# An early-fusion block on one core: a new order of the steps that stand between the text tree and the turns over token chunks

## The chip, the core and the metric

The kernel runs on one core of a Trainium2 chip. The metric is the device time of one execution in microseconds (us). Three runs of the kernel before took 368.16, 370.26 and 368.32 us; their median is 368.32 us.

## The reference

The input is a batch of 64 pairs of an image (128 x 128) and 32 text symbols. Three parts follow one another.

- **Image tokens.** A two-level Haar transform of the image gives seven maps. Each is resized to 8 x 8, and the seven values at each of the 64 places are multiplied by a 7 x 64 matrix. That makes 64 tokens of 64 numbers.
- **Text tokens.** Each of 2048 structures is a binary tree with 8 leaves and 7 inner nodes. Leaves are normed rows of a table. At each node the operator's row and the two children go through one matrix and a layer norm: `h = layer_norm(concat(op, left, right) @ W + b)`. The roots are looked up for the 32 symbols of each pair.
- **The block.** On the 96 tokens of each pair: a layer norm; attention in a window of three tokens at distances 1, 2 and 3 (`softmax(q . k) @ v`, a mean over the three distances, a projection), added to the tokens; then a layer norm, a router that picks 2 of 8 experts by its logits, and `y = sum over experts of w_e * (gelu(xn @ W1[e] + b1[e]) @ W2[e] + b2[e])`, added to the tokens again.

## The kernel before, in words

The tokens lie as 48 columns of 128 rows in the tile `hall`. Four columns form a **chunk**; there are 12 chunks (k = 0 to 11), the first 8 from the images.

The program has one instruction stream for each engine, written out by hand: `sync` (SP), `gpsimd` (POOL), `scalar` (ACT), `tensor` (PE) and `vector` (DVE). Nothing reorders them. Where an engine needs another's result, it waits on a semaphore, and all that is written behind the wait on that engine waits too.

Each stream has two stretches.

- **The tree**, `tree(s)` for s = 0 to 10. The 2048 trees are worked in 8 groups of 256. Level 1 of group s is in step s, level 2 of group s-1 in the same step, level 3 of group s-2. For a level, TensorE multiplies (`level1`, `level2`, `level3`), ScalarE squares the result (`square`, L668), VectorE sums the squares (`sums`, L1272), GpSimd takes the inverse root (`root_of`, L467 and L469), VectorE scales (`scaled(g, 0)` and `scaled(g, 1)`, L1280), TensorE transposes (`turn1`, L966; `turn2`, L977), and ScalarE copies the transpose out of PSUM (`save_zt`, L675 and L677). The roots are scaled by ScalarE (`scale_fin`, L685) and finished by GpSimd (`finish`). From step 2 on, steps also hold work on chunks: their first norm (`stats1`, `norm1`, `z1_`), its transpose (`transpose1`), and the projection to keys and values (`project(n, ...)`, copied out by `save_uv`, L744).
- **The turns**, `turn(k)` for k = 2 to 14. Turn k holds for chunk k the attention: `scores(k)` (DVE L380 and L1345 and five small ones), `exponents(k)` (ACT L792), `attend(k)` (DVE L1366 to L1379 and two products L385), `last_values(k)` (POOL L385) and `add_values(k)`, nine matmuls that sum the nine weighted values in PSUM. Then `stats2(k)` adds that sum to `hall` and takes the statistics of the second norm (DVE L1390 to L1396), `norm2` (POOL) and `z2_` (ACT L771) norm it, `transpose2` (PE L1076) and `save_z2T` (ACT L796) turn it, `logits` (PE), `top2`, `chosen` and `weights` (DVE) choose the experts. The experts of chunk k-2 are in the same turn: `hidden` and `experts` (PE), `gelu` (ACT L779), `save_y2T`, `turned`, `weigh`, `summed`, `combine`.

Chunks 0 and 1 have their attention and their second norm before the turns, between the tree's last steps. That is the place of the change. The matmuls all go through the helper at L852, so a line number alone does not tell them apart in the profile; the tiles that they read do: `tab` level 1, `z1T` level 2, `z2Tt` level 3, `zT` the projection, `z2T` with `wrg` the router's logits, `z2T` with `w1g` the experts' hidden layer, and `img,cst` with 256 columns `add_values`. A matmul of 32-bit numbers is two records in the trace, so the nine of `add_values` are 18.

The waits that matter around the change:

- `level2(7)` waits for `save_zt(7, 0)` and for `scaled(6, 1)`, since both use the same PSUM bank;
- `turn2(7)` waits for `scaled(7, 1)` and for `scale_fin(6)`; `level3(7)` for `save_zt(7, 1)`;
- `transpose2(0)` waits for `z2_(0)`, and `attend(1)` for `exponents(1)`;
- the first `gelu` loads another function table on ScalarE ahead of itself, and that load waits for `hidden(0, 0)`;
- `weights(0)` waits for `gap(0)` on ScalarE.

## Time and profile before

| quantity | value |
|---|---|
| median of three runs | 368.32 us |
| the profiled execution's own time | 370.55 us |
| its span | 368.7 us |
| granted TensorE clock over the span | 0.921 of full |
| TensorE busy | 315.5 us, 86% |
| VectorE busy | 233.3 us, 63% |
| GpSimd busy | 212.1 us, 58% |
| ScalarE busy | 197.5 us, 54% |
| chain that ended last, by engine | PE 46%, POOL 16%, ACT 12%, DVE 11%, issue 10%, DMA 4% |

The table is read in this order. The busy shares tell which engine is full on average; the chain tells which one the end waited for at each moment. The profiled execution took 2.23 us more than the median of the runs, and 1.85 us of its time lie outside the span. A step of the tree takes 10 to 14 us in its later part (TensorE starts the level-1 work of four consecutive steps at 58.2, 72.2, 82.1 and 95.5 us). A turn takes some 21 us (`add_values` starts at 187.26 and at 208.49 us in two consecutive turns). The tree's step 7 begins on TensorE at 95.5 us, and the first instruction of the turns' experts stands at 136.0 us.

### The profile page before, as it was taken

What the parts mean: (1) busy time and instruction counts of PE and PEld (TensorE: products, weight loads), DVE (VectorE), ACT (ScalarE), POOL (GpSimd) and SP (SyncE); (2) the same over time, 40 slices, a digit from 0 to 9 for tenths busy, and PEclk for the clock granted to TensorE, in tenths of its full rate; (3) what the DMA queues carried; (4) which work ended last, traced back from release to release, by engine and by line L of the source; (5) the groups of instructions that cost most, each with busy time, mean ns of one, the idle gap of its engine ahead of it and who ended that gap; (6) DMA issues with size and microseconds to landing.
All of it is one profiled execution on the core that took longest, in us unless ns stands there. A gap on an engine that the chain in (4) does not pass through costs nothing.

```text
span 368.7 us, 6939 instructions
## 1 busy us (share of the span) xinstructions
PE 315.5 (86%) x2394; PEld 186.9 (51%) x2394; DVE 233.3 (63%) x815; ACT 197.5 (54%) x424; POOL 212.1 (58%) x272
## 2 busy tenths in 40 slices
PE   7968998998967779999887888889999979799880
PEld 3366886686856534536352534535363626263220
DVE  3245533547536668696868788666969696961621
ACT  1423446465524247575648576674939372728450
POOL 3005468758953463676959586792938383816233
PEclk9899989598695589999999999989999999999998
DMA  6994311300000000001000000100000000000000
GB/s 216 425 414 154 111 71 51 114 9 9 2 8 9 0 7 11 0 0 27 4 19 12 15 14 7 24 0 14 4 14 3 14 0 15 2 14 1 17 14 14
DMA packets 7235, 17.13 MB, mean 46 GB/s; under 512 B 3360, under 2 KB 5152, under 8 KB 6560
## 3 DMA queue, kind: packets, MB, share of 16 engines
q1 hardware_dynamic: 6544, 16.07, 12.2%
q0 software_dynamic: 512, 0.53, 0.7%
q8 instruction: 19, 0.31, 0.4%
q10 hardware_dynamic: 144, 0.09, 0.1%
q14 instruction: 16, 0.13, 0.1%
HBM read 14.52 MB, written 2.16 MB: 45 GB/s over the span
## 4 chain that ended last, share of the span: by engine, by line
PE 46%; POOL 16%; ACT 12%; DVE 11%; issue 10%; DMA 4%; SPq 0%; POOLq 0%; DVEq 0%; ACTq 0%
PE PS L852 41%; POOL rt L469 4%; ACT img L779 4%; PE PS L1112 3%; POOL hall L514 3%; POOL r L534 3%; DMA img<-in_img 3%; ACT zall L756 2%; ACT img L771 2%; POOL plast L380 1%; POOL rt L467 1%; DVE dm L1407 1%; DVE st L1393 1%; DVE img L385 1%; POOL nm L531 1%
## 5 line engine op out<-in xcount | busy, mean ns | idle before, releaser
L852 PE MATMUL PS<-z2T,w1g 64*128 64x512 f32 x192 | 54.4, 644 | 16.3 <-ACT img L779 16.2
L779 ACT ACTIVATE img<-PS,wts 128x512 f32<-128x512 f32 x96 | 60.3, 679 | 9.7 <-PE PS L852 9.1
L852 PE MATMUL PS<-img,cst 128*128 128x256 f32 (+1 forms) x248 | 57.0, 449 | 0.6 <-DMA img<-in_img 0.6
L852 PE MATMUL PS<-img,wts 128*64 128x512 f32 x192 | 53.3, 634 | 4.6 <-DVE img L1439 4.6
L852 PEld LDWEIGHTS PS<-img,cst 128*128 128x128 f32 (+1 forms) x248 | 42.1, 186 | 15.9 <-issue 8.4
L787 ACT ACTIVATE img<-PS,wts 128x512 f32<-128x512 f32 x48 | 32.8, 683 | 18.9 <-PE PS L852 18.8
L380 POOL TENSOR_TENSOR plast<-reg,zall 128x768 f32<-128x768 f32 x12 | 21.7, 1812 | 34.5 <-DVE wf L1429 34.5
L1439 DVE TENSOR_TENSOR img<-PS,wf 128x512 f32<-128x512 f32 x48 | 32.9, 685 | 11.7 <-PE PS L1112 11.5
L852 PE MATMUL PS<-tab,reg 128*128 128x64 bf16 x768 | 31.8, 203 | 2.3 <-issue 2.3
L852 PEld LDWEIGHTS PS<-tab,reg 128*128 128x128 bf16 x768 | 30.4, 105 | 6.5 <-issue 6.5
L1112 PE MATMUL PS<-cst,img 128*128 128x128 f32 x192 | 30.9, 284 | 3.0 <-ACT img L787 3.0
L1112 PEld LDWEIGHTS PS<-cst,img 128*128 128x128 f32 x192 | 20.7, 140 | 24.5 <-issue 15.0
L467 POOL TENSOR_SCALAR rt<-ss 128x8 f32<-128x8 f32 (+2 forms) x24 | 7.2, 300 | 43.9 <-DVE ss L1272 42.9
L1272 DVE TENSOR_REDUCE ss<-sq 128x8 f32<-128x512 f32 (+2 forms) x24 | 10.8, 454 | 33.4 <-ACT sq L668 33.4
L744 ACT COPY reg<-PS 128x384 f32<-128x384 f32 x48 | 20.6, 482 | 18.9 <-PE PS L852 18.0
L852 PEld LDWEIGHTS PS<-z2T,w1g 64*128 64x128 f32 x192 | 15.3, 187 | 30.5 <-ACT img L779 22.6
L469 POOL TENSOR_TENSOR rt<-rt,nh 128x8 f32<-128x8 f32 (+2 forms) x24 | 29.1, 1211 | 2.0
L852 PEld LDWEIGHTS PS<-img,wts 128*64 128x64 f32 x192 | 9.6, 136 | 37.7 <-issue 23.6
L852 PE MATMUL PS<-opab,reg 128*128 128x64 bf16 x224 | 27.6, 209 | 0.0
L852 PE MATMUL PS<-mv,zT 64*128 64x384 f32 x96 | 27.3, 632 | 0.2
L668 ACT ACTIVATE sq<-PS 128x512 f32<-128x512 f32 (+2 forms) x24 | 10.1, 419 | 32.4 <-PE PS L852 32.4
L531 POOL TENSOR_SCALAR nm<-mm 128x4 f32<-128x4 f32 x24 | 9.1, 378 | 31.0 <-DVE mm L1396 28.0
(143 smaller groups left out, 612.8 us busy)
## 6 DMA issues: line engine op xcount, KB each, us to landing
reg<-idrows SPq DMA_DIRECT2D x8, 960.0 KB, 7.0
img<-in_img SPq DMA_DIRECT2D x4, 1024.0 KB, 7.9
out<-hall SPq DMA_DIRECT2D x24, 64.0 KB, 2.0
wts<-in_wts SPq DMA_DIRECT2D x1, 1391.0 KB, 17.3
roots<-fin SPq DMA_DIRECT2D x8, 64.0 KB, 1.6
tbl<-in_tbl SPq DMA_DIRECT2D x1, 289.0 KB, 2.9
hall<-roots,tok POOLq DMA_INDIRECT x16, 2.6
idi<-in_ids SPq DMA_DIRECT2D x1, 120.0 KB, 2.7
```

The source lines that it names most:

```text
L380: return eng.tensor_tensor(out, u, window(D, zall, k * CH, i, 0), ALU.mult)
L467: t = n_pw.add(pool.tensor_scalar(out, var, scale, add, ALU.mult, ALU.add))
L469: pool.tensor_tensor(out, out, nh[:, 0:n], ALU.pow).then_inc(done, 1)
L514: pool.indirect_dma_start(out=hall[:, IMG_T + j, :], out_offset=None, in_=x["roots"], in_offset=bass.IndirectOffsetOnAxis(ap=tok[:, j:j + ...
L531: n_pw.add(pool.tensor_scalar(nm[:, :], mm[:, :, 0], -1.0, None, ALU.mult))
L534: t = n_pw.add(pool.tensor_tensor(r[:, :], r[:, :], nh[:, 0:CH], ALU.pow))
L744: act.copy(uv[:, bass.ds(slot(chunk_of(n) * CH) + t, 1), :], PS[:, uv_banks(n)[t % 2], 0:2 * ND * D].unsqueeze(1)).then_inc(uv_saved, 1)
L779: act.activation(hT[:, e % NHT, :, :], PS[:, 2 + e % 2, :].rearrange("p (t n) -> p t n", t=CH), ACT.Gelu, bias=b1[:, e:e + 1]).then_inc(h_ ...
L787: act.activation(y2T[:, q % 2, :], PS[:, 4 + q % 2, :], ACT.Identity, bias=b2c[:, q:q + 1]).then_inc(y2T_saved, 1)
L852: return pe.matmul(out, lhsT, rhs, start=start, stop=stop, skip_group_check=True)
L1112: i = pe.transpose(PS[:, 4 + q % 2, P * t:P * t + P], y2T[:, q % 2, P * t:P * t + P], ident[:, :])
L1439: dve.tensor_tensor(split(ybuf[:, q, :]), split(PS[:, 4 + q % 2, :]), w, ALU.mult).then_inc(y_saved, 1)
```

## The change

The change writes another order for the instructions behind the tree's step 7 on four engines. The number and size of the instructions stay the same.

- **TensorE.** Step 8 of the tree is written out. `project(4, (0, 1))` now stands ahead of `level2(7)`, and `project(4, (2, 3))` right behind it. `transpose2(0)`, `turn2(6)`, `level3(6)` and `logits(0)` follow. `add_values(1)` moves from behind step 9 to ahead of it.
- **ScalarE.** `z2_(0)` moves out of step 7 to behind `save_uv(4, (2, 3))`, and with it `scale_fin(5)`; `exponents(1)` stands ahead of `save_z2T(0)`.
- **VectorE.** `scores(1)` moves into step 7, ahead of `scaled(6, 1)`; `attend(1)` moves ahead of `scaled(7, 1)`, `sums(6, 2)` and `top2(0)`.
- **GpSimd.** `last_values(1)` moves ahead of `root_of(6, 2)`.
- **A bank.** `add_values(1)` writes PSUM bank 4 instead of bank 6. The router's logits of chunk 1 stay in bank 6. One wait is added: the first matmuls of `experts(0, 0)` wait until `stats2(1)` has read bank 4.

```diff
--- before.py
+++ after.py
@@ -368,6 +368,10 @@
 
         def sum_bank(k):
 
+            return (3, 4)[k] if k < 2 else 6
+
+        def logit_bank(k):
+
             return 3 if k == 0 else 6
 
         def products(i):
@@ -500,6 +504,8 @@
                     root_of(s - 1, 1)
                 if 2 <= s < 7:
                     norm1(s - 2)
+                if s == 8:
+                    last_values(1)
                 if 2 <= s <= 9:
                     root_of(s - 2, 2)
                 if 3 <= s < 7:
@@ -608,7 +614,6 @@
             last_products(1)
             tree(7)
             tree(8)
-            last_values(1)
             bias(4)
             tree(9)
             pool.wait_ge(wf_ready, 1)
@@ -708,20 +713,12 @@
                     exponents(0)
                 if 1 <= s <= 8:
                     square(s - 1, 1)
-                if s == 8:
-                    save_z2T(0)
                 if first:
                     save_uv(s - 3, (0, 1))
-                if s == 8:
-                    save_uv(4, (0, 1))
                 if 2 <= s <= 9:
                     square(s - 2, 2)
                 if first:
                     save_uv(s - 3, (2, 3))
-                if s == 7:
-                    z2_(0)
-                if s == 8:
-                    save_uv(4, (2, 3))
                 if s == 0:
                     act.wait_ge(yt_done, 1)
                     act.copy(yt[:, :, :], PS[0:D, 3, :].rearrange("p (i n) -> p i n", i=4)).then_inc(yt_saved, 1)
@@ -836,9 +833,18 @@
                     save_uv(k + 3, (2, 3))
 
 
-            for s in range(9):
+            for s in range(8):
                 tree(s)
+            save_zt(7, 0)
+            save_uv(4, (0, 1))
+            square(7, 1)
+            save_uv(4, (2, 3))
+            z2_(0)
+            scale_fin(5)
             exponents(1)
+            save_z2T(0)
+            save_zt(6, 1)
+            square(6, 2)
             tree(9)
             gap(0)
             tree(10)
@@ -1025,17 +1031,10 @@
                     level2(s - 1)
                 if first:
                     project(s - 3, (0, 1))
-                if s == 8:
-                    transpose2(0)
-                    project(4, (0, 1))
                 if 2 <= s <= 9:
                     level3(s - 2)
                 if first:
                     project(s - 3, (2, 3))
-                if s == 8:
-                    pe.wait_ge(wg_ready, 1)
-                    logits(0)
-                    project(4, (2, 3))
                 if s == 0:
                     columns_turned()
                 if s == 1:
@@ -1080,7 +1079,7 @@
 
                 pe.wait_ge(z2T_ready, k + 1)
                 for t in range(CH):
-                    o = PS[:, sum_bank(k), LOG + NE * t:LOG + NE * t + NE]
+                    o = PS[:, logit_bank(k), LOG + NE * t:LOG + NE * t + NE]
                     i = mm(o, z2T[0:D, k % 2, t, :], wrg[0:D, :], True, True)
                 i.then_inc(lg_done, 1)
 
@@ -1099,6 +1098,8 @@
                     hidden(k, q + 1)
                 if not (k == 0 and q < 2):
                     pe.wait_ge(y_saved, k * (NE // 2) + q - 1)
+                if k == 0 and q == 0:
+                    pe.wait_ge(var2, 2)
                 for s in range(2):
                     e = 2 * q + s
                     i = mm(PS[D * s:D * s + D, 4 + q % 2, :], w2[:, e, :],
@@ -1164,10 +1165,19 @@
 
             columns_transformed()
             pe.wait_ge(tab_ready, 1)
-            for s in range(9):
+            for s in range(8):
                 tree(s)
+            turn1(7)
+            project(4, (0, 1))
+            level2(7)
+            project(4, (2, 3))
+            transpose2(0)
+            turn2(6)
+            level3(6)
+            pe.wait_ge(wg_ready, 1)
+            logits(0)
+            add_values(1)
             tree(9)
-            add_values(1)
             pe.wait_ge(lg_used, 1)
             pe.wait_ge(uv_saved, 5 * CH)
             hidden(0, 0)
@@ -1298,6 +1308,8 @@
                     scaled(s, 0)
                 if 2 <= s <= 9:
                     sums(s - 2, 2)
+                if s == 7:
+                    scores(1)
                 if 1 <= s <= 8:
                     scaled(s - 1, 1)
                 if s < 6:
@@ -1398,7 +1410,7 @@
 
             def top2(k):
                 dve.wait_ge(lg_done, k + 1)
-                dve.tensor_tensor(rl[:, :, :], PS[:, sum_bank(k), LOG:LOG + CH * NE].rearrange("p (t e) -> p t e", e=NE),
+                dve.tensor_tensor(rl[:, :, :], PS[:, logit_bank(k), LOG:LOG + CH * NE].rearrange("p (t e) -> p t e", e=NE),
                                   br[:, :].unsqueeze(1).to_broadcast([P, CH, NE]), ALU.add).then_inc(lg_used, 1)
                 apart(dve, lg_used, k + 1)
                 for t_ in range(CH):
@@ -1451,10 +1463,11 @@
             tree(6)
             attend(0)
             tree(7)
-            scores(1)
-            tree(8)
+            sums(7, 1)
+            attend(1)
+            scaled(7, 1)
+            sums(6, 2)
             top2(0)
-            attend(1)
             chosen()
             tree(9)
             weights(0)
```

On ScalarE, the stretch from the end of step 7 to `exponents(1)`. `img<-hall,nm,r` is `z2_(0)`, `fin` is `scale_fin(5)`, `z1T` and `z2Tt` are the copies `save_zt`, `z2T` is `save_z2T(0)`, `reg` is `save_uv`, `PS<-lg` is `exponents(1)`. Before:

```order
L771 ACTIVATE img<-hall,nm,r 128x128 x4
L685 ACTIVATE fin<-PS,rt 128x64 x2
L675 COPY z1T<-PS 128x512
L677 COPY z2Tt<-PS 128x256
L668 ACTIVATE sq<-PS 128x256
L796 COPY z2T<-PS 128x512
L744 COPY reg<-PS 128x384 x2
L668 ACTIVATE sq<-PS 128x128
L744 COPY reg<-PS 128x384 x2
L792 ACTIVATE PS<-lg 128x36
```

Now:

```order
L680 COPY z1T<-PS 128x512
L741 COPY reg<-PS 128x384 x2
L673 ACTIVATE sq<-PS 128x256
L741 COPY reg<-PS 128x384 x2
L768 ACTIVATE img<-hall,nm,r 128x128 x4
L690 ACTIVATE fin<-PS,rt 128x64 x2
L789 ACTIVATE PS<-lg 128x36
L793 COPY z2T<-PS 128x512
L682 COPY z2Tt<-PS 128x256
L673 ACTIVATE sq<-PS 128x128
```

`z2_(0)` stood first and now stands behind both halves of `save_uv` and behind the square of level 2 (`sq<-PS 128x256`). The other copy, `save_zt(6, 1)`, went from ahead of that square to behind `save_z2T(0)`.

On VectorE, the end of step 7. `z<-PS,rt 128x256` is `scaled(6, 1)`, the seven rows from `img<-reg,zall` to `lg<-lg,PS` are `scores(1)`, `ss<-sq 128x4` is `sums(7, 1)`. Before:

```order
L1272 TENSOR_REDUCE ss<-sq 128x2
L1280 TENSOR_TENSOR z<-PS,rt 128x256
L380 TENSOR_TENSOR img<-reg,zall 128x768
L1345 TENSOR_REDUCE lg<-img 128x12
L380 TENSOR_TENSOR img<-reg,zall 128x768
L1345 TENSOR_REDUCE lg<-img 128x12
L1348 TENSOR_REDUCE lg<-plast 128x12
L1355 TENSOR_REDUCE PS<-lg 128x12
L1357 TENSOR_TENSOR lg<-lg,PS 128x36
L1272 TENSOR_REDUCE ss<-sq 128x4
L1272 TENSOR_REDUCE ss<-sq 128x2
```

Now:

```order
L1282 TENSOR_REDUCE ss<-sq 128x2
L384 TENSOR_TENSOR img<-reg,zall 128x768
L1357 TENSOR_REDUCE lg<-img 128x12
L384 TENSOR_TENSOR img<-reg,zall 128x768
L1357 TENSOR_REDUCE lg<-img 128x12
L1360 TENSOR_REDUCE lg<-plast 128x12
L1367 TENSOR_REDUCE PS<-lg 128x12
L1369 TENSOR_TENSOR lg<-lg,PS 128x36
L1290 TENSOR_TENSOR z<-PS,rt 128x256
L1282 TENSOR_REDUCE ss<-sq 128x4
L1378 TENSOR_SCALAR den<-PS 128x36
```

`scaled(6, 1)` went from ahead of all of `scores(1)` to behind it, and `attend(1)` (`den<-PS` begins it) follows `sums(7, 1)` at once.

On TensorE, from `turn1(7)` (`cst,z 128x128 x4`) to the first `hidden` (`z2T,w1g`). Before:

```order
L966 MATMUL PS<-cst,z 128x128 x4
L977 MATMUL PS<-cst,z 128x128 x2
L852 MATMUL PS<-wg,z1T 128x64
...
L1076 MATMUL PS<-cst,img 128x128 x4
L852 MATMUL PS<-mv,zT 128x384 x2
...
L852 MATMUL PS<-wrg,z2T 128x8 x4
L852 MATMUL PS<-mv,zT 128x384 x2
L977 MATMUL PS<-cst,z 128x128 x2
...
L852 MATMUL PS<-img,cst 128x256 x9
L852 MATMUL PS<-z2T,w1g 128x512 x4
```

Now:

```order
L972 MATMUL PS<-cst,z 128x128 x4
L858 MATMUL PS<-mv,zT 128x384 x2
L858 MATMUL PS<-wg,z1T 128x64
...
L858 MATMUL PS<-mv,zT 128x384 x2
L1075 MATMUL PS<-cst,img 128x128 x4
L983 MATMUL PS<-cst,z 128x128 x2
...
L858 MATMUL PS<-wrg,z2T 128x8 x4
L858 MATMUL PS<-img,cst 128x256 x9
L983 MATMUL PS<-cst,z 128x128 x2
...
L858 MATMUL PS<-z2T,w1g 128x512 x4
```

`cst,z 128x128 x2` is `turn2`: of group 6 it went from ahead of level 2 to behind `transpose2(0)` (`cst,img 128x128 x4`); of group 7 it now stands behind `add_values(1)` (`img,cst 128x256 x9`).

## Rows read from the trace of the kernel before

**Rows 1.** Page: busy time, its share of the span, instructions of each engine.
```profile
PE 315.5 (86%) x2394; PEld 186.9 (51%) x2394; DVE 233.3 (63%) x815; ACT 197.5 (54%) x424; POOL 212.1 (58%) x272
```

**Rows 2.** Chain of waits, 84 to 175 us: start, length, work (one merged piece).
```profile
144.50 6.17 PE PS L852 x26
```

**Rows 3.** Timeline of TensorE: start, length, line, output and inputs, [idle before, releaser].
```profile
101.23 4.05 PE L852 MATMUL PS<-img,cst 128*128 128x256 f32 x18
...
106.88 0.64 PE L966 MATMUL PS<-cst,z 128*128 128x128 f32 x4
112.58 0.66 PE L977 MATMUL PS<-cst,z 128*128 128x128 f32 x2 [5.06 <-ACT fin L685]
113.03 0.62 PE L852 MATMUL PS<-wg,z1T 128*128 128x64 f32 x2
...
115.33 1.09 PE L1076 MATMUL PS<-cst,img 128*128 128x128 f32 x4
116.36 1.65 PE L852 MATMUL PS<-mv,zT 64*128 64x384 f32 x4
...
119.25 1.66 PE L852 MATMUL PS<-wrg,z2T 64*128 64x8 f32 x7
...
124.19 0.66 PE L977 MATMUL PS<-cst,z 128*128 128x128 f32 x2 [1.58 <-ACT fin L685]
125.31 0.69 PE L852 MATMUL PS<-wg,z2Tt 128*128 128x64 f32 x2 [0.46 <-ACT z2Tt L677]
...
126.50 5.70 PE L852 MATMUL PS<-img,cst 128*128 128x256 f32 x18
...
135.97 1.57 PE L852 MATMUL PS<-z2T,w1g 64*128 64x512 f32 x4 [2.70 <-ACT img L779]
```

**Rows 4.** Timeline of VectorE, 107 to 133 us.
```profile
107.32 0.58 DVE L1272 TENSOR_REDUCE ss<-sq 128x4 f32<-128x256 f32 x2
110.86 0.42 DVE L1280 TENSOR_TENSOR z<-PS,rt 128x256 f32<-128x256 f32 x1 [2.96 <-POOL rt L469]
111.20 0.99 DVE L380 TENSOR_TENSOR img<-reg,zall 128x768 f32<-128x768 f32 x1
...
116.54 0.41 DVE L1272 TENSOR_REDUCE ss<-sq 128x4 f32<-128x256 f32 x1
...
123.64 0.20 DVE L1366 TENSOR_SCALAR den<-PS 128x36 f32<-128x36 f32 x1 [1.62 <-ACT PS L792]
...
128.67 0.27 DVE L1272 TENSOR_REDUCE ss<-sq 128x2 f32<-128x128 f32 x1
...
129.45 0.19 DVE L1429 TENSOR_TENSOR wf<-se 128x32 f32<-128x32 f32 x1
132.34 0.42 DVE L1390 TENSOR_TENSOR hall<-hall,PS 128x256 f32<-128x256 f32 x1 [2.70 <-PE PS L852]
```

**Rows 5.** Timeline of ScalarE, 109 to 134 us.
```profile
109.50 1.65 ACT L771 ACTIVATE img<-hall,nm,r 128x128 f32<-128x128 f32 x4 [2.13 <-POOL nm L536]
...
118.04 0.86 ACT L744 COPY reg<-PS 128x384 f32<-128x384 f32 x2 [0.99 <-PE PS L852]
...
126.73 0.28 ACT L668 ACTIVATE sq<-PS 128x128 f32<-128x128 f32 x1 [1.47 <-PE PS L852]
...
130.04 0.52 ACT L685 ACTIVATE fin<-PS,rt 128x64 f32<-128x64 f32 x2 [2.94 <-POOL rt L469]
133.35 1.28 ACT L779 ACT_TABLE_LOAD   x1 [2.79 <-PE PS L852]
```

**Rows 6.** Timeline of GpSimd: its products for `add_values(1)`.
```profile
125.55 1.48 POOL L385 TENSOR_TENSOR img<-at,reg 128x768 f32<-128x768 f32 x1 [4.54 <-DVE PS L1379]
```

**Rows 7.** Stretches: ends and length, busy time (instructions) per engine, granted clock PEclk, DMA.
```profile
107.50:126.50 19.00, 11.89 (x57) 8.77 (x57) 10.34 (x28) 6.89 (x19) 7.70 (x15) 0.54 0.02 4
126.50:132.10 5.60, 5.60 (x21) 4.44 (x19) 3.00 (x18) 0.89 (x4) 4.80 (x7) 0.72 0.05 12
...
136.00:140.00 4.00, 4.00 (x11) 1.19 (x12) 3.79 (x14) 3.23 (x8) 1.51 (x4) 0.57 0.07 16
```

## The prediction

> **What bounds the kernel now.** I read the page's busy shares first: TensorE is busy for 86% of the span, the others for 54% to 63% [rows 1]. Then the chain: a piece of 6.17 us of TensorE alone, without a wait, ends at 150.67 us [rows 2]. TensorE had worked without a gap since 135.97 us, where the experts' work begins [rows 3]. So whatever the change does before 135.97 us reaches the end by one number: when that matmul starts, which waits for the first two `gelu`. What stands in the way of them is the ramp from 107 to 136 us, and there TensorE is not full: 11.89 of 19.00 us up to 126.5, at a granted clock of 0.54, mostly the lower level of 1.2 GHz [rows 7]. The rows to see are the waits of 5.06 us (`turn2(6)` for `scale_fin(5)`), 1.58 and 0.46 us (`turn2(7)`, `level3(7)`), and 2.70 us (for `gelu`) [rows 3].
>
> **The change, part by part.** No instruction is added or dropped, so the sum is made of start times in the profiled execution (370.55 us). I follow the new order from 107 us on. A duration "from start to start" is the difference of two rows.
>
> 1. *TensorE runs on, then waits for VectorE.* `turn1(7)` ends at 107.5 as before [rows 3]. `project(4, (0, 1))` follows at full clock, about half of its 1.65 us, to 108.3. `level2(7)` cannot follow: it waits for `scaled(6, 1)`, which used to stand ahead of `scores(1)` and now stands behind. `scores(1)` can start when the sums end, at 107.9; from start to start it takes 116.54 - 111.20 = 5.34 us; `scaled(6, 1)` another 0.42 [rows 4]. That gives 113.65, against 113.03 before: **+0.6 us**, and the wait of 5 us has only changed its releaser. The inverse root that `scaled(6, 1)` waited for (110.86) is hidden under `scores(1)`; without that cover it would cost nothing until 113.2.
> 2. *ScalarE becomes the next wait.* It stands in `square(7, 1)` until `level2(7)` is through, and `z2_(0)`, done by 111.15 before, is now queued behind it and behind `save_uv(4, (2, 3))`. `level2(7)` takes 2.30 us (113.03 to 115.33), so the projection starts at 115.95; from its start to the end of the pair of copies it took 118.90 - 116.36 = 2.54 [rows 3, 5]; so 118.5. `z2_(0)` takes 1.65 [rows 5]: 120.1. TensorE has been idle from 117.6, for 2.5 us; `transpose2(0)` starts 4.8 us later than before.
> 3. *To `add_values(1)`.* `transpose2(0)` 1.03 (115.33 to 116.36); `turn2(6)` and its copy 1.12 (124.19 to 125.31); `level3(6)` 1.19 (125.31 to 126.50) and a little more for the copy that now waits its turn behind `save_z2T(0)`, 0.1; `logits(0)` 1.5 of its 1.66 before the next can start [rows 3]. That gives 125.1, against 126.50: **1.4 us earlier**. Its operands are there: `attend(1)` starts once `exponents(1)` has followed `z2_(0)` and `scale_fin(5)`, at 120.7, and `last_values(1)` ends 127.03 - 123.64 = 3.39 us behind its start, at 124.1, or 124.4 if the `finish(5)` and root ahead of it hold it up [rows 4, 6].
> 4. *`add_values(1)` itself.* At the upper level of the clock it takes 4.05 us, in the row of before 5.70, since the clock rose within it (0.72 of full over the stretch) [rows 3, 7]. From 4.05 and 18 records, one is 0.22 us at 2.4 GHz and 0.44 at 1.2; 5.7 us is 7.5 slow and 10.5 fast ones, so the clock rose 3.3 us in, at 129.8. The unknown is when it rises now. All fast: 4.05. All slow: 7.9. I take the same moment as before, 129.8, since what TensorE does ahead of it is as thin as before: 10.6 slow and 7.4 fast, 6.3 us, to **131.4**. That lies between 5.7, if the rise comes as long after its start as before, and 7.9.
> 5. *The end of the tree is laid bare.* Before, `turn2(7)` and `level3(7)` stood ahead of `add_values(1)`, and what follows from them ran beside it on other engines. Now it runs behind it. From `turn2(7)`: transpose and copy 1.12 at the lower clock; `level3(7)` to its square 1.42 (125.31 to 126.73); square 0.28; `sums(7, 2)` 0.3; the root and its way to ScalarE 1.1 (128.94 to 130.04); `scale_fin(7)` 0.52; the table load 1.28 and two `gelu`, together 2.62 (133.35 to 135.97) [rows 3 to 5]. The sum is 7.4 us; with TensorE's part at the upper clock about 0.85 less, 6.5. So the experts start at 131.4 + 6.5 = 137.9, against 135.97: **+1.9 us**. The wait was for the table and `gelu` alone (2.70 us) and is now 3.9 us for all of it.
> 6. *VectorE's own path.* `weights(0)` waits for `gap(0)`, which stands behind `square(7, 2)`. From the start of `sums(7, 2)` to the end of `weights(0)` were 129.64 - 128.67 = 0.97 us, with no wait in it [rows 4]. So `stats2(1)` starts at 131.4 + 0.9 + 0.8 + 0.3 + 1.0 = 134.4, against 132.34: **+2.1 us**. The added wait of `experts(0, 0)` for `stats2(1)` is over at 136.1, ahead of 137.9: nothing. The other bank: nothing either, since both orders leave one writer at a time.
> 7. *The clock behind it.* Between 136 and 140 us the clock was 0.57 [rows 7]: it had fallen behind the wait of 2.70 us. A wait of 3.9 us does not make that better. I price it at nothing, with 0 and 1.7 us (a repeat of the 4.00 us of that stretch at 0.57 instead of 1.00) as bounds.
>
> The sum is +1.9 to +2.1 us, so **+2.0**, on 370.55 in the profiled execution. The median of the runs shown lies 2.23 us below that execution; I carry the difference over to it: 368.32 + 2.0 = 370.3, and round up to 370.4 for step 7.
>
> The table load deserves a doubt. In the row it takes 1.28 us and the first `gelu` follows at once, but ScalarE had been idle for 2.79 us ahead of it [rows 5]; now it follows directly on `scale_fin(7)`. The Trainium skill ("ScalarE: Activation LUTs", What ACT_TABLE_LOAD costs) gives 1283 ns for the load and about 1380 ns more for a drain, for every switch. For the load this trace agrees; for the drain no row here shows it. By that page, as an estimate, the sum would be +3.4 instead of +2.0.
>
> **The rivals.** About 1%, 3.7 us, is what a measurement of this kernel can tell from no change.
>
> - *Slower: the clock stays down through `add_values(1)`.* For it: it was down from 112.6 to 129.8 in spite of 10 us of work without a gap, and the work ahead of `add_values(1)` now has a hole of 2.5 us more. Against it: `add_values` itself raised it before, in 3.3 us. Price: 7.9 instead of 6.3, +1.6; TensorE's part of step 5 at the lower clock, +0.85: +4.5 in all, 372.8. It decides when the rise comes later than 133 us.
> - *Slower: ScalarE's switch is longer behind work.* If the load can't start until the engine has run empty, up to half of the idle 2.79 us ahead of it in the row was cover: +1.4, hence 371.7, within 1%. The drain in the Trainium skill ("ScalarE: Activation LUTs", What ACT_TABLE_LOAD costs) would be this.
> - *Faster: the clock does not fall, or rises early.* With everything from 113.65 on at the upper level: `level2(7)` -1.15, projection -0.8, transposes and copies -0.65, `level3(6)` -0.6, logits -0.5, `add_values(1)` 4.05 for 6.3, -2.3: -6.0 in all, 364.3, which is -1.1%. Against it: the wait ahead of it is 5.3 us, and one of 5.06 let the clock fall.
> - *No change: the delay is absorbed.* If VectorE, and not TensorE, carries the turns, or if a gather of roots does, the ramp's +2.0 can be lost: 368.3. For it: the other engines are busy for up to 63%. Against it: no gap on TensorE from 135.97 to 150.67, and VectorE is late by as much.
> - *The order pays as it reads.* If `scores(1)` early makes `add_values(1)` start early and the rest follows, the gain is the 1.4 us of step 3: 366.9. Step 5 speaks against it.
>
> **How the numbers follow.** The forecast has 0.50; the clock down 0.17; the longer switch 0.08; the fast clock 0.07; absorbed 0.10; pays 0.08. The range goes from 366.5 (the order pays, with the scatter of one run) to 373.5 (the clock down and a part of step 7); outside are most of the fast clock and the sum of all bad bounds. Faster by over 1% (below 364.6) is the fast clock and nearly nothing else: 0.08. Slower by over 1% (above 372.0) is the clock down and the upper part of the forecast and of the switch: 0.22. Within 1%: 0.70.
>
> **What would show it.** Step 1: `level2(7)` released by VectorE's `scaled(6, 1)` at about 113.6. Step 2: `z2_(0)` near 118.5 and a wait of 2.5 us ahead of `transpose2(0)`, released by ScalarE. Step 3: `add_values(1)` starts near 125.1. Step 4: it takes 5.7 to 6.3 us. Step 5: the table load starts right behind `scale_fin(7)`, and the experts' second hidden layer at about 137.9. Step 6: `stats2(1)` near 134.4. I would be wrong if `scores(1)` ran much faster or slower beside GpSimd's norm, if the clock rose at another moment, or if a turn gave the two microseconds back.

## The result

The changed kernel took 374.87 us (median of 373.64, 375.25, 374.62 and 375.11), against 368.74 us for the kernel before. The ratio is 1.0167, with a 95% interval of 1.0124 to 1.021, so it is slower, by 1.2 to 2.1%. The forecast was 370.4 with a range of 366.5 to 373.5, and the measured time lies outside it.

That first sample of four turned out to be a high one. In two later samples the same kernel stood at 372.62 us (12 executions) against 370.19 (ratio 1.0038, 0.9998 to 1.0078, which does not exclude no change) and at 372.68 (7 executions) against 369.19 (1.0107, 1.0066 to 1.0147). Ratios, and the numbers pooled over samples, leave out the slow executions, those over 1.5% above the fastest of their kernel in the same sample, while the median given for a single sample has all of them. Pooled, the 21 executions of the changed kernel have a median of 372.68 us, and the 98 of the kernel before 369.44: **+3.2 us, 0.9%**.

The page of the changed kernel, busy time per engine (answers [rows 1]):

```profile
span 371.8 us, 6939 instructions
PE 313.8 (84%) x2394; PEld 187.7 (50%) x2394; DVE 234.3 (63%) x815; ACT 197.2 (53%) x424; POOL 213.0 (57%) x272
```

The work is the same; the span is 3.1 us longer (368.7 before), and the profiled execution's own time is 373.64 us for 370.55, 3.09 more. TensorE's timeline of the changed kernel, the rows that answer [rows 3] (start, length, line, output and inputs, idle time before and its releaser):

```profile
106.32 0.64 PE L972 MATMUL PS<-cst,z 128*128 128x128 f32 x4
106.88 0.92 PE L858 MATMUL PS<-mv,zT 64*128 64x384 f32 x4
113.60 0.66 PE L858 MATMUL PS<-wg,z1T 128*128 128x64 f32 x2 [5.80 <-DVE z L1290]
...
120.19 1.12 PE L1075 MATMUL PS<-cst,img 128*128 128x128 f32 x4 [2.48 <-ACT img L768]
...
122.25 0.69 PE L858 MATMUL PS<-wg,z2Tt 128*128 128x64 f32 x2 [0.52 <-ACT z2Tt L682]
...
125.36 6.74 PE L858 MATMUL PS<-img,cst 128*128 128x256 f32 x18
131.94 0.38 PE L983 MATMUL PS<-cst,z 128*128 128x128 f32 x2
...
133.51 1.13 PE L858 MATMUL PS<-z2T,w1g 64*128 64x512 f32 x4
138.47 2.08 PE L858 MATMUL PS<-z2T,w1g 64*128 64x512 f32 x4 [3.83 <-ACT img L776]
140.48 1.98 PE L858 MATMUL PS<-img,wts 128*64 128x512 f32 x4
142.39 1.12 PE L1075 MATMUL PS<-cst,img 128*128 128x128 f32 x4
...
150.13 4.15 PE L858 MATMUL PS<-img,cst 128*128 128x256 f32 x18
```

There the steps can be read one by one. `level2(7)` starts at 113.60, released by VectorE's scaling (forecast 113.65); `transpose2(0)` at 120.19 behind a wait of 2.48 us for ScalarE's `z2_(0)` (forecast 120.1 and 2.5); `add_values(1)` at 125.36 (125.1); the experts' second hidden layer at 138.47 behind 3.83 us for `gelu` (137.9 and 3.9). VectorE and ScalarE of the changed kernel, which answer [rows 4] and [rows 5]:

```profile
112.93 0.19 DVE L1369 TENSOR_TENSOR lg<-lg,PS 128x36 f32<-128x36 f32 x1
113.04 0.42 DVE L1290 TENSOR_TENSOR z<-PS,rt 128x256 f32<-128x256 f32 x1
116.58 0.42 DVE L1282 TENSOR_REDUCE ss<-sq 128x4 f32<-128x256 f32 x1 [3.12 <-ACT sq L673]
...
133.93 0.29 DVE L1282 TENSOR_REDUCE ss<-sq 128x2 f32<-128x128 f32 x1 [6.18 <-ACT sq L673]
...
134.73 0.19 DVE L1441 TENSOR_TENSOR wf<-se 128x32 f32<-128x32 f32 x1
134.95 0.42 DVE L1402 TENSOR_TENSOR hall<-hall,PS 128x256 f32<-128x256 f32 x1
```

```profile
118.48 1.65 ACT L768 ACTIVATE img<-hall,nm,r 128x128 f32<-128x128 f32 x4
120.03 0.51 ACT L690 ACTIVATE fin<-PS,rt 128x64 f32<-128x64 f32 x2
...
135.32 0.52 ACT L690 ACTIVATE fin<-PS,rt 128x64 f32<-128x64 f32 x2 [1.33 <-POOL rt L473]
135.86 1.28 ACT L776 ACT_TABLE_LOAD   x1
137.15 1.27 ACT L776 ACTIVATE img<-PS,wts 128x512 f32<-128x512 f32 x2
```

`scaled(6, 1)` runs at once behind `scores(1)`. `sums(7, 2)` waits 6.18 us for the square of level 3, and `stats2(1)` (`hall<-hall,PS`) starts at 134.95 behind `weights(0)`, where the forecast had 134.4. The table's load follows 0.02 us behind `scale_fin(7)`.

What the forecast priced at nothing is in the stretches (ends and length, busy time and instructions of PE, PEld, DVE, ACT, POOL, granted clock, DMA), which answer [rows 7]:

```profile
126.50:132.10 5.60, 5.60 (x19) 4.48 (x17) 1.18 (x10) 0.00 (x0) 0.81 (x2) 0.63 0.05 12
132.10:136.00 3.90, 2.08 (x15) 0.98 (x12) 1.83 (x11) 1.41 (x6) 1.61 (x3) 1.00 0.00 0
136.00:140.00 4.00, 1.53 (x4) 0.51 (x4) 3.83 (x9) 2.58 (x4) 3.68 (x6) 0.68 0.00 0
140.00:144.00 4.00, 4.00 (x12) 1.51 (x12) 3.73 (x16) 3.77 (x9) 1.29 (x5) 0.50 0.07 16
```

In the trace of before the clock fell behind the wait of 2.70 us and was up again at 140 us. There the stretch behind 140 us and the start of `add_values(2)` are:

```profile
140.00:144.00 4.00, 4.00 (x24) 2.07 (x23) 3.20 (x10) 2.68 (x5) 3.14 (x5) 1.00 0.02 6
```

```profile
146.50 4.15 PE L852 MATMUL PS<-img,cst 128*128 128x256 f32 x18
```

Here, behind the wait of 3.83 us, it is at the lower level (0.50, 1.2 GHz) for the whole stretch to 144 us, and TensorE, which is full there, works through the experts of chunk 0 more slowly: from the second hidden layer to `add_values(2)` it took 11.7 us (138.47 to 150.13), against 10.5 before (135.97 to 146.50). No wait stands in either stretch, and the same matmuls take longer: 2.08 us for 1.57 at H, 1.12 for 0.91 in the transposes.

### The profile page after: what moved, and what is told of

It is laid out like the page before. It is cut to its first block, busy times and chain, and to the rows that moved or that the text cites. A ratio compares the mean times of both kernels' runs of the same rounds, so it can differ in the third digit from the quotient of the medians.

```text
span 371.8 us, 6939 instructions
## 1 busy us (share of the span) xinstructions
PE 313.8 (84%) x2394; PEld 187.7 (50%) x2394; DVE 234.3 (63%) x815; ACT 197.2 (53%) x424; POOL 213.0 (57%) x272
## 4 chain that ended last, share of the span: by engine, by line
PE 45%; POOL 17%; DVE 14%; ACT 12%; issue 9%; DMA 1%; POOLq 0%; DVEq 0%; SPq 0%; ACTq 0%
PE PS L858 41%; POOL rt L473 4%; ACT img L776 4%; POOL hall L520 3%; PE PS L1113 3%; POOL r L540 3%; POOL plast L384 2%; ACT img L768 2%; DVE img L384 1%; ACT zall L753 1%; DVE lg L1357 1%; DVE img L1451 1%; ACT zall L638 1%; DVE dm L1419 1%; DVE st L1405 1%
## 5 line engine op out<-in xcount | busy, mean ns | idle before, releaser
L858 PE MATMUL PS<-img,cst 128*128 128x256 f32 (+1 forms) x248 | 57.8, 450 | 0.0
L1451 DVE TENSOR_TENSOR img<-PS,wf 128x512 f32<-128x512 f32 x48 | 32.9, 686 | 11.7 <-PE PS L1113 11.5
L1113 PE MATMUL PS<-cst,img 128*128 128x128 f32 x192 | 30.9, 284 | 3.0 <-ACT img L784 3.0
L1113 PEld LDWEIGHTS PS<-cst,img 128*128 128x128 f32 x192 | 20.7, 140 | 24.5 <-issue 15.0
L858 PEld LDWEIGHTS PS<-tab,reg 128*128 128x128 bf16 x768 | 31.3, 107 | 3.6 <-issue 3.5
L473 POOL TENSOR_TENSOR rt<-rt,nh 128x8 f32<-128x8 f32 (+2 forms) x24 | 29.1, 1211 | 2.0
L540 POOL TENSOR_TENSOR r<-r,nh 128x4 f32<-128x4 f32 x24 | 25.7, 1069 | 2.0
L858 PE MATMUL PS<-opab,reg 128*128 128x64 bf16 x224 | 26.7, 204 | 0.0
L858 PE MATMUL PS<-mv,zT 64*128 64x384 f32 x96 | 25.0, 583 | 0.2
```

The source lines that it names most:

```text
L473: pool.tensor_tensor(out, out, nh[:, 0:n], ALU.pow).then_inc(done, 1)
L540: t = n_pw.add(pool.tensor_tensor(r[:, :], r[:, :], nh[:, 0:CH], ALU.pow))
L858: return pe.matmul(out, lhsT, rhs, start=start, stop=stop, skip_group_check=True)
L1113: i = pe.transpose(PS[:, 4 + q % 2, P * t:P * t + P], y2T[:, q % 2, P * t:P * t + P], ident[:, :])
L1451: dve.tensor_tensor(split(ybuf[:, q, :]), split(PS[:, 4 + q % 2, :]), w, ALU.mult).then_inc(y_saved, 1)
```

## The experiments

TensorE's order up to `turn1(7)` is the same in all kernels, but it starts anywhere between 103.2 and 108.5 us: the granted clock up to 103 us was 0.93 in the trace with the earliest start and 0.82 in that with the latest. So I measure in each trace from the start of `turn1(7)`: to the start of `add_values(1)`, to the experts' second hidden layer (H), and to the start of `add_values(2)`, behind which the kernels no longer differ by much: from there to the end of the span all 17 traces take 221.7 to 222.3 us. The fillers of b_fill to d_fill are explained further down. All in us:

| kernel | to `add_values(1)` | to H | to `add_values(2)` | median, before beside it | ratio (95%) |
|---|---|---|---|---|---|
| before | 19.6 | 29.1 | 39.6 | | |
| before_again | 20.4 | 29.9 | 40.5 | 369.61, 369.44 | 0.9999 (0.997 to 1.0028) |
| the change | 19.0 | 32.2 | 43.8 | 374.87, 368.74 | 1.0167 (1.0124 to 1.021) |
| after_again | 18.3 | 30.9 | 42.4 | 372.62, 370.19 | 1.0038 (0.9998 to 1.0078) |
| after_third | 18.3 | 31.0 | 42.4 | 372.68, 369.19 | 1.0107 (1.0066 to 1.0147) |
| a_scale | 16.1 | 28.1 | 39.3 | 368.11, 369.44 | 0.9983 (0.9945 to 1.0021) |
| a_zfirst | 16.5 | 29.2 | 40.7 | 366.51, 369.44 | 0.9881 (0.982 to 0.9941) |
| a_two | 12.4 | 24.6 | 36.0 | 366.78, 370.19 | 0.9898 (0.9864 to 0.9932) |
| a_tree9 | 22.5 | 33.0 | 42.9 | 371.81, 369.44 | 1.0066 (1.0037 to 1.0094) |
| a_latefin | 19.1 | 31.1 | 42.7 | 371.27, 368.95 | 1.0063 (1.0028 to 1.0098) |
| a_tail | 19.1 | 30.7 | 42.0 | 371.15, 369.19 | 1.0055 (1.0018 to 1.0092) |
| b_fill | 16.6 | 25.2 | 34.5 | 363.89, 370.19 | 0.9825 (0.9771 to 0.988) |
| b_fill2 | 16.6 | 24.5 | 34.5 | 364.40, 368.95 | 0.9881 (0.9842 to 0.992) |
| a_fill | 17.9 | 31.6 | 40.7 | 369.14, 370.19 | 0.994 (0.9899 to 0.998) |
| a_fill2 | 15.1 | 27.1 | 37.6 | 366.10, 368.95 | 0.9918 (0.9892 to 0.9944) |
| c_fill | 13.5 | 24.6 | 37.8 | 367.64, 368.95 | 0.9953 (0.9925 to 0.9982) |
| d_fill | 13.5 | 24.6 | 35.9 | 364.71, 369.19 | 0.9886 (0.9838 to 0.9935) |

**Both kernels again.** No edit.

> The kernel before once more, unchanged, for more executions and a second trace. Theory A (the clock): the profiled execution of before at 370.55 us is a slow one of its kind, because the granted clock dipped between 240 and 247 us; the others, at 368.2 to 369.2, have a granted clock above 0.921 over the span, by some 0.005 to 0.01. Theory B (the order alone): the clock is the same in all and the 2 us lie in waits.

> The changed kernel once more, unchanged. Theory A (waits of the new order, made larger by the granted clock): the median stays 4 to 6 us above before, and from turn1(7) to add_values(2) a second trace takes 43 to 45 us, against 39.6 in the trace of before. Rival (the first four runs were an unlucky draw of the clock): the median comes down to 2 to 3 us above before, as in the prediction.

> The changed kernel a third time. Theory A (the order costs 2 to 3 us at the clock that executions usually get; the first sample of four was a low draw of the clock, 0.910): 2 to 3 us above before by the medians, and executions at a clock near 0.91 lie near 375 us. Rival (the first sample is typical): 5 to 6 us above.

For before_again, theory A holds in the level: executions at 0.921 to 0.922 took 370.3 to 370.5 us, those at 0.930 from 368.2 to 369.4. It does not hold in the place. The trace of its execution of 368.22 us has the same dip as the trace of before (0.76 from 240 to 247 us in both), and its span is 2.3 us shorter because `turn1(7)` starts 3.2 us earlier, of which the stretch behind takes 0.8 back. For after_again the rival came true and theory A failed: the median is 2.4 us above before, and `add_values(2)` comes 42.4 us behind `turn1(7)`, not 43 to 45. after_third was expected with that in mind, and its theory A holds in the main: 3.5 us above before by the medians, a little over its 2 to 3, far from the rival's 5 to 6, and an execution at 0.910 took 374.72 us.

The kernel before scatters from 366.7 to 373.0 us over the 98 executions, and the time follows the granted clock of the execution (correlation -0.76). Its executions below 0.9155 of full clock have a median of 371.9 us, those from there to 0.9265 of 369.9, those above of 368.3. For the changed kernel the three are 374.7, 372.7 and, with two executions only, 369.1. At like clock the change costs 2.8 and 2.7 us (0.9 at the high end). The first four executions had 0.919, 0.910, 0.910 and 0.910, the 17 others mostly 0.923. So the 6.1 us of the first sample were the order's 2.7 to 3.2 and a low draw of the clock. Why just those four drew it stays open: the only trace among them is of the fastest.

**The wait for VectorE, undone alone** (a_scale).

```diff
+                if 1 <= s <= 8:
+                    scaled(s - 1, 1)
                 if s == 7:
                     scores(1)
-                if 1 <= s <= 8:
-                    scaled(s - 1, 1)
```

> The changed kernel with scaled(6, 1) ahead of scores(1) on VectorE, as before. Theory A: level2(7) starts when the inverse root is there, near 111.3 instead of 113.6, all behind it follows 2.3 us earlier, and the time falls by 2.3 us, to 372.6. Rival (the clock): no more than 1 us, since the wait ahead of level2(7) is still 3 us long and the clock falls as before.

**The wait for ScalarE, undone alone** (a_zfirst), and both (a_two).

```diff
             save_uv(4, (0, 1))
+            z2_(0)
+            scale_fin(5)
             square(7, 1)
             save_uv(4, (2, 3))
-            z2_(0)
-            scale_fin(5)
```

> The changed kernel with z2_(0) and scale_fin(5) ahead of square(7, 1) on ScalarE. Theory A (waits in a queue set the ramp): the wait of 2.48 us ahead of transpose2(0) goes, add_values(1) starts 2.3 to 2.5 us earlier (near 122.9 in the profile), and the time falls by 2.5 us against the changed kernel, to 372.4; more, down to 370.5, if the clock rises earlier too. Rival (only the clock counts): the time stays within 1 us of the changed kernel, because add_values(1) then runs longer at the lower clock.

> The changed kernel with both z2_(0) and scale_fin(5) ahead of square(7, 1), and scaled(6, 1) ahead of scores(1). Theory A: both waits on TensorE shrink, that ahead of level2(7) to 3.4 us and that ahead of transpose2(0) to nothing; add_values(1) starts 2.2 us earlier than with scaled(6, 1) alone moved, and the time falls to 365 to 366 us, faster than before. Rival: another wait takes the place (operands of add_values(1), or the switch of the function table), and no more than 1 us is gained on the kernel with one of them.

TensorE's timeline of a_scale, a_zfirst and a_two, the row of `level2(7)` or of `transpose2(0)` and that of `add_values(1)`:

```profile
108.07 0.41 PE L858 MATMUL PS<-wg,z1T 128*128 128x64 f32 x2 [3.43 <-DVE z L1290]
...
119.23 5.70 PE L858 MATMUL PS<-img,cst 128*128 128x256 f32 x18
```

```profile
117.74 1.11 PE L1075 MATMUL PS<-cst,img 128*128 128x128 f32 x4
...
122.92 6.35 PE L858 MATMUL PS<-img,cst 128*128 128x256 f32 x18
```

```profile
113.09 0.41 PE L858 MATMUL PS<-wg,z1T 128*128 128x64 f32 x2 [3.08 <-DVE z L1290]
...
119.04 0.43 PE L858 MATMUL PS<-wg,z2Tt 128*128 128x64 f32 x2 [1.58 <-ACT z2Tt L682]
...
120.94 5.84 PE L858 MATMUL PS<-img,cst 128*128 128x256 f32 x18
133.15 2.08 PE L858 MATMUL PS<-z2T,w1g 64*128 64x512 f32 x4 [3.83 <-ACT img L776]
```

With the scaling first, the wait ahead of level 2 falls from 5.80 to 3.43 us, and `add_values(2)` comes 3.1 to 4.5 us earlier in the trace than in the three of the change; by the ratio the change's loss is gone (0.9983). With the norm first, there is no wait ahead of the transposes any more, and `add_values(2)` comes 1.7 to 3.1 us earlier. Both fit theory A's waits. The times that it gave, 372.6 and 372.4, were missed by 4.5 and 5.9 us, because they were counted from 374.87, the high first sample. a_zfirst's ratio of 0.9881 is not a gain over before that can be trusted. It rests on four executions with clocks of 0.934 to 0.962, while two others at 0.922 to 0.923 took 370.41 and 370.63 us, where the changed kernel takes 372.7 and the kernel before 369.9. Its trace says the same: 40.7 us to `add_values(2)`, against 39.6 and 40.5 before. So this move gives back most of the loss, and no more is shown. With both moves, `add_values(1)` starts 12.4 us behind `turn1(7)` instead of 18.3 to 19.0, and the time is 1.0% below before. At 366.78 us it is still 0.8 above what was expected (365 to 366): a new wait of 1.58 us ahead of `level3(6)` took the place, and the wait of 3.83 us for `gelu` is still whole.

**The tree's end ahead of `add_values(1)` again** (a_tree9).

```diff
+            tree(9)
             add_values(1)
-            tree(9)
```

> The changed kernel with tree(9) ahead of add_values(1) on TensorE, as before. Theory A: the end of the tree is no longer laid bare, but turn2(7) then waits for scale_fin(6) until 126.3 and add_values(1) starts near 128.7 instead of 125.4; the two nearly cancel, so the time changes by -1 to +1 us. Rival (step 5 of the prediction is the whole cost): it falls by 2 us or more.

The wait for `gelu` is 2.70 us again, but `turn2(7)` now waits for `scale_fin(6)`, and `add_values(1)` starts 22.5 us in:

```profile
126.37 0.66 PE L983 MATMUL PS<-cst,z 128*128 128x128 f32 x2 [1.02 <-ACT fin L690]
127.49 0.69 PE L858 MATMUL PS<-wg,z2Tt 128*128 128x64 f32 x2 [0.46 <-ACT z2Tt L682]
...
128.68 6.74 PE L858 MATMUL PS<-img,cst 128*128 128x256 f32 x18
...
139.18 1.13 PE L858 MATMUL PS<-z2T,w1g 64*128 64x512 f32 x4 [2.70 <-ACT img L776]
```

In the trace H is 0.8 to 2.0 us later than in those of the change. The median lies 3.1 us below the first sample, but only 0.9 below the pooled 372.68, and at like clock (0.9155 to 0.9265) the two take 372.6 and 372.7 us. So the rival, a gain of 2 us or more, falls. Step 5 is a real cost, but where the ramp is late already, either order of the two pays about the same.

**The tree's end behind the first `gelu`** (a_latefin), **and the statistics of chunk 1 ahead of `weights(0)`** (a_tail: both).

```diff
 (ScalarE, turn 2)
                     gelu(k - 2, 1)
+                if k == 2:
+                    tree(10)
 (ScalarE, ahead of the turns)
             gap(0)
-            tree(10)
 (VectorE)
             chosen()
+            stats2(1)
             tree(9)
             weights(0)
-            stats2(1)
 (GpSimd)
+            norm2(1)
             tree(9)
             pool.wait_ge(wf_ready, 1)
             last_products(2)
-            norm2(1)
```

> The changed kernel with scale_fin(7) on ScalarE behind the first two gelu instead of ahead of the function table's load. Theory A (the end of the tree, laid bare, is queued ahead of gelu): the wait ahead of the experts' second hidden layer falls from 3.83 to 2.70 us and the time by about 1.1 us, or somewhat more with the clock. Rival (the load or the stores of the roots set it): no change, or a loss if finish(7) makes the roots' gather late.

> The changed kernel with scale_fin(7) behind the first two gelu, as in a_latefin, and with stats2(1) ahead of sums(7, 2) and weights(0) on VectorE and norm2(1) ahead of root_of(7, 2) and last_products(2) on GpSimd. Theory A (the second tail, through VectorE and GpSimd, takes over once the first is shortened): the waits of 0.39 and 0.49 us ahead of transpose2(1) and the hidden layer behind it go, z2_(1) starts at once behind scale_fin(7), and the time is 0.5 to 1.5 us below a_latefin's distance to before (+2.3). Rival (no tail counts): +2.3 or more.

In a_latefin the wait for `gelu` fell to 2.70 us as expected, and 0.9 of the 1.1 us came back as new waits, for `z2_(1)` and for the `gelu` queued behind it:

```profile
137.30 1.96 PE L859 MATMUL PS<-z2T,w1g 64*128 64x512 f32 x4 [2.70 <-ACT img L776]
...
141.48 0.66 PE L1076 MATMUL PS<-cst,img 128*128 128x128 f32 x4 [0.39 <-ACT img L768]
142.62 1.13 PE L859 MATMUL PS<-z2T,w1g 64*128 64x512 f32 x4 [0.49 <-ACT img L776]
```

In a_tail the first of these is gone and 0.31 us remain of the second, but a new wait of 0.41 us for VectorE's `weigh` stands ahead of `add_values(2)`. The trace shows 0.7 us less to `add_values(2)`, 0.4 of it ahead of H, where `add_values(1)` took 6.38 us for 6.78. The medians, +2.3 and +2.0 over before, can't tell it from nothing. The expected 0.5 to 1.5 us were not reached, and the run is inconclusive by the time.

**The clock by itself** (b_fill, b_fill2; a_fill, a_fill2). TensorE's waits are filled with matmuls whose result nobody reads; the first pair had too many of them for the changed kernel.

```diff
+            def fill(n, bank=4):
+                for _ in range(n):
+                    mm(PS[:, bank, 0:384], ident[:, :], wts[:, 1728:2112], True, True)
 (changed kernel)
             project(4, (0, 1))
+            fill(12)        8 in a_fill2
             level2(7)
             project(4, (2, 3))
+            fill(5)         3 in a_fill2
             transpose2(0)
...
             hidden(0, 0)
+            fill(8, 5)      5 in a_fill2
```

> The kernel before with its idle time filled in the same way: 11 such matmuls ahead of turn2(6), 3 ahead of turn2(7), 5 behind hidden(0, 0), for the waits of 5.06, 1.58 and 2.70 us. Theory A: the clock stays up, the time falls by 4 to 6 us against before. Rival (the clock is not set by these waits): no change within 1 us.

> The changed kernel with idle time of TensorE filled by matmuls whose results nobody reads: 12 behind project(4, (0, 1)), 5 ahead of transpose2(0), 8 behind hidden(0, 0), each 0.43 us at the upper clock, so they fit in the waits of 5.80, 2.48 and 3.83 us. Theory A (the clock makes the new waits larger): the clock stays up from 107 to 140 us, add_values(1) takes 4.05 us, the time falls by 6 us or more against the changed kernel, and what remains against the filled kernel before is the order's own waits, about +2.4 us. Rival (the order alone costs 5 us): the time falls less, and the distance to the filled kernel before stays 5 us.

> The filled kernel before with 7, 2 and 4 fillers (4.6, 1.3 and 2.6 us). Theory A: like its first trial or up to 1 us faster, near 363 us. Rival (what helped was not the clock): it comes back towards 370 as fillers are taken out.

> The filled changed kernel with fillers of the right number: the first trial showed 0.66 us for one at the upper clock, not 0.43, so 12, 5 and 8 were too many. Now 8, 3 and 5 (5.3, 2.0 and 3.3 us). Theory A (the clock is a large part, the order's own waits the rest): faster than the first trial by 1 to 2 us, and above the filled kernel before by 2.5 to 4 us, which is then the order's cost without the clock. Rival: no better than the first trial, the distance still 5 us.

A filler takes 0.66 us at the upper clock (16 records in 5.43 us), not the 0.43 that I took from a row with half as many input rows, so a_fill was held up by its own fillers and is no fair pair. A stretch and `add_values(1)` of b_fill2 and then of a_fill2:

```profile
107.50:126.50 19.00, 15.82 (x91) 10.51 (x89) 13.08 (x45) 7.69 (x23) 12.40 (x19) 1.00 0.03 7
```

```profile
121.65 4.15 PE L852 MATMUL PS<-img,cst 128*128 128x256 f32 x18 [0.49 <-DVE img L385]
```

```profile
107.50:126.50 19.00, 17.92 (x83) 12.01 (x82) 12.45 (x43) 6.41 (x19) 10.96 (x18) 0.91 0.02 4
```

```profile
122.14 5.61 PE L858 MATMUL PS<-img,cst 128*128 128x256 f32 x18
```

In that stretch the clock was 0.50 to 0.63 in the five traces of the two kernels unfilled, and is 1.00 and 0.91 here. The kernel before gains 1.2 to 1.8% by it; b_fill's ratio is the lowest of the study. The rival, that the clock is not set by these waits, falls. Of the times expected, b_fill's 4 to 6 us below before came out at 6.3, and b_fill2's 363 us at 364.40. a_fill's 6 us below the changed kernel was not reached: 369.14 us is 5.7 below the first sample and 3.5 below the pooled median.

The pair does not settle how much of the order's cost is the clock's. Theory A held that the clock makes that cost larger, so that filling would shrink the distance of the two kernels. In the traces the distance is 3.1 us filled (37.6 and 34.5) and 1.9 to 4.2 unfilled, by the medians 1.7 us filled (below the 2.5 to 4 expected) and 3.2 unfilled. But in a_fill2 the clock was not up throughout: `add_values(1)` took 5.61 us, against 4.15 in b_fill2, so 1.5 of the 3.1 us are the clock's and some 1.6 are left for the waits. The rows of the unfilled kernels have a part of it too: `add_values(1)` is 0.5 to 1.0 us longer in the three traces of the change than in the two of before, and the stretch from H to `add_values(2)` 0.9 to 1.2 us. What is shown: the order still costs about 1.7 us with most of the clock restored. What stays open: the exact share of the clock, since no changed kernel ran with it up throughout.

**A version from what was learnt** (c_fill, d_fill). Both moves of a_two, `exponents(1)` behind `save_zt(6, 1)`, `scale_fin(7)` as in a_latefin, and 4 fillers each ahead of `level2(7)` and behind `hidden(0, 0)`; d_fill adds the moves of a_tail.

> A new version from what the runs showed: the changed kernel with z2_(0) and scale_fin(5) ahead of square(7, 1), scaled(6, 1) ahead of scores(1), exponents(1) behind save_zt(6, 1), scale_fin(7) behind the first two gelu, and 4 fillers ahead of level2(7) and 4 behind hidden(0, 0). Theory A: the waits add up, so it is faster than the kernel with the two moves (366.8 on the same chip) by 2 to 4 us, 363 to 365, about the filled kernel before or better. Rival: the moves share one gain, and it stays at 366 or more.

> c_fill with the same move of stats2(1) and norm2(1). Theory A: the wait of 2.04 us ahead of transpose2(1) and the fall of the clock behind it go, so the time falls from 367.6 to 363.5 to 365, that is 1.1 to 1.5% below before. Rival (the wait of 2.42 us ahead of add_values(1) sets it all the same): no better than c_fill, 0.5% below before.

c_fill was a miss, and the rival's 366 or more came true; here is what its timeline shows:

```profile
117.78 5.84 PE L859 MATMUL PS<-img,cst 128*128 128x256 f32 x18 [2.42 <-DVE img L389]
...
128.87 1.13 PE L859 MATMUL PS<-z2T,w1g 64*128 64x512 f32 x4
...
133.05 0.66 PE L1076 MATMUL PS<-cst,img 128*128 128x128 f32 x4 [2.04 <-ACT img L768]
134.19 1.37 PE L859 MATMUL PS<-z2T,w1g 64*128 64x512 f32 x4 [0.49 <-ACT img L776]
```

It reaches H as early as b_fill2 (24.6 and 24.5 us) and then waits 2.04 us for `z2_(1)`, whose statistics are queued behind `weights(0)` and whose norm is queued behind `last_products(2)`; the clock falls behind that wait (0.70 from 136 to 140 us). With that queue mended, d_fill has waits of 1.25 and 0.49 us in the place and a clock of 1.00 there. The row of the first:

```profile
131.28 0.66 PE L1076 MATMUL PS<-cst,img 128*128 128x128 f32 x4 [1.25 <-ACT img L768]
```

The time is 364.71 us, within the expected 363.5 to 365, ratio 0.9886. The trace reaches `add_values(2)` 1.9 us earlier than c_fill's (35.9 for 37.8), while the intervals of the two ratios just overlap. So the trace shows the second tail, which a_tail could not show in the time, once TensorE is early enough to meet it. Both beat the two kernels of the case; b_fill, with no instruction of the kernel before moved, does it as well.

## Why the prediction was wrong

Point by point, by its own steps:

1. *`level2(7)` behind `scores(1)`*: right, 113.60 for 113.65. GpSimd's norm ran beside the products and was slowed (its small second operation took 0.95 us), which cost nothing, since the root was still ready ahead of the end of `scores(1)`. The +0.6 us of the step is within the scatter of the traces, though: `level2(7)` starts 7.3, 6.5 and 6.5 us behind `turn1(7)` in the three of the change, 6.2 and 6.9 in the two of before.
2. *`z2_(0)` behind `square(7, 1)` and the copies*: right, 118.48 for 118.5, and the wait of 2.48 us for 2.5. a_zfirst shows that this one queue is worth most of the change's loss (2.2 of 2.7 us at like clock).
3. *`add_values(1)` earlier by 1.4 us*: 1.1 in the trace of the result, at 125.36 for 125.1.
4. *Its length*: 6.74 us for 6.3; 6.29 and 6.30 in the other two traces. Inside its bounds of 5.7 and 7.9.
5. *The bare end of the tree*: 6.53 us (131.94 to 138.47) for 6.5. The doubt about the table load is settled for this kernel: it took 1.28 us directly behind `scale_fin(7)`, with 0.02 us ahead of it and 0.01 us behind. The Trainium skill ("ScalarE: Activation LUTs", What ACT_TABLE_LOAD costs) has a drain of about 1380 ns with each switch; this trace does not show one, and the measurement decides.
6. *VectorE's own path*: 134.95 for 134.4, and not felt, since TensorE at the lower clock was later still. Where TensorE was earlier, it was felt: waits of 0.9 us in a_latefin and 2.5 us in c_fill. The added wait of `experts(0, 0)` cost nothing, as forecast (no wait ahead of 140.48).
7. *The clock behind the wait, priced at nothing*: **this step failed.** From H to `add_values(2)` the three traces took 11.7, 11.4 and 11.4 us, against 10.5 and 10.5 in the two of before. The term is +0.9 to +1.2 us, and the prediction took its lower bound, 0, though it said itself that the longer wait "does not make that better". a_latefin, where the wait was 2.70 us again, took 11.6 us there, of which 0.9 were new waits, so 10.7 of work. The length of the wait alone does not decide it: in a_tree9, behind the same 2.70 us, the clock stayed at 1.00 from 136 to 144 us. In the profiled execution H came 0.6 us later than forecast (0.3 from step 3, 0.3 from step 4), step 7 added 1.1, and 0.5 came back behind `add_values(2)`, where the clock is 1.00 from 240 to 247 us and 0.76 in both traces of before. That turns the forecast's +2.0 into the measured +3.1.

**The larger failure is the step from the profiled execution to the median.** The prediction took 2.23 us off, as in the first three runs of before, as if every kernel would draw the clock as they had. The median of the changed kernel's first sample lay 1.23 us above its profiled execution instead. Of the 4.5 us between 370.4 and 374.87, this carry-over is 3.5 and the sum of the steps 1.0. By the pooled medians the carry-over is nearly the same for both, -1.1 us (369.44 for 370.55) and -1.0 (372.68 for 373.64). So the sample's draw, and not the order, put the time outside the range: the pooled median, 372.68 us, lies inside it.

The range had the same fault. It was made of the terms' bounds, with three executions of before between 368.16 and 370.26 us as the only scatter. The same kernel takes 366.7 to 373.0 us, and the difference of its two traces lies ahead of the place of the change: `turn1(7)` starts at 103.70 us in one and at 106.88 in the other. With step 7 right the forecast would have been about 371.5, and a scatter of 3.2 us to both sides would have ended at 374.7, just short of 374.87.

Of the rivals none came true: the clock was not down through all of `add_values(1)`, nor did it hold; nothing was absorbed. The chance of 0.22 for slower by over 1% was spent mainly on a mechanism that did not occur.

## What to carry to other kernels

Where an instruction moves, ask what it stands behind on its own engine, not only when its operands are there: `z2_(0)` had been ready since 111 us and ran at 118.5, because a square ahead of it waited for TensorE. That was worth most of the loss, and the trace of before was enough to see it. Price the clock behind every wait that a change makes longer, compare two kernels at like clock and in many executions, take the scatter between executions from their granted clocks before a range is drawn, and try cheap filler work in a bottleneck's waits before moving instructions around.

## What was not expected of the hardware

- Executions of one kernel differ by 6.3 us (1.7%), and the granted clock of TensorE goes with it: 371.9 us below 0.9155 of full, 368.3 above 0.9265.
- Filling TensorE's waits of 5.1, 1.6 and 2.7 us with matmuls without use raised the clock from 107 to 126 us from 0.54 to 1.00 and made the kernel 1.2% (b_fill2) to 1.8% (b_fill) faster.
- A GpSimd operation of 0.19 us took 0.95 us while VectorE multiplied two tiles from the same memory, and both ended within 0.1 us of each other. In the trace of before, with VectorE on no such product, it took 0.19 us. The changed kernel's two rows, then that of before:

```profile
108.01 0.95 DVE L384 TENSOR_TENSOR img<-reg,zall 128x768 f32<-128x768 f32 x1
```

```profile
108.06 0.95 POOL L538 TENSOR_SCALAR r<-mm 128x4 f32<-128x4 f32 x1
```

```profile
107.87 0.19 POOL L532 TENSOR_SCALAR r<-mm 128x4 f32<-128x4 f32 x1
```
